# Diagonal mask on VectorE, half steps in a written order, and one-head score units with a four-bank ring in full attention

### What is the reference?

```python
scores = einsum('bhqd,bhkd->bhqk', Q, K) / 4
scores = where(triu(ones, 1), -1e9, scores) * head_gates[:, :, None, None]   # causal
attn = softmax(scores); out = einsum('bhqk,bhkd->bhqd', attn, V) @ wo.T + bo
...
scores = einsum('bnqd,bnkd->bnqk', q, k) / 16                                 # full
out = einsum('bnqk,bnkd->bnqd', softmax(scores), v)
```

### Which lines change?

- Causal stage: the mask on the diagonal block of the maxima's scores is no longer added by two small matmuls; VectorE adds it from a constant (`C.above`) while it takes the maximum (`tensor_tensor_reduce`).
- The `masked` sums are two matmuls of 512 columns instead of eight of 128.
- The maxima keep their sign (the rows they are multiplied by hold -1 instead of 1).
- The order of each half step is written out, one letter an item (m = smax, u = unit, U = unit with its two sides swapped, p = values_in, s = shift, k = masked, t = ctx, j = project, v = values, r = turn, o = out, c = combine, w = weight, e = evacuate).
- Full stage: a unit is one head (512 columns) instead of two (1024); the scores have three banks instead of four, the ring four instead of three.

```diff
-NB = 3
+RING = {True: 3, False: 4}
+SCORES = {True: 4, False: 3}
...
+ORDER = {
+    True: (
+        "cwUmUmmsktjmjmmpmUmmUjmmpmmUmujrmUmuooppe",
+        "cwmmUmummsumummupmUmmUpmmkmumUtpmummupmmUmUmmpmumummpmmumuvmmvppe",
+        "cwummUmmsmUmmmpmkmummtmumupmUmUppe",
+        "cwUmmmsUmmmkUmmumpmumumtpmmUUmpmmUmUmpmmUmmuprmmUmumpmmoummpmuope"),
+    False: (
+        "cmmuummuumumumpuummustuumumpmmmuuujummmpmumumupuummumpuumujjmuumumpmuumjumummppe",
+        "cuumummuumsummumupmuumtummupmumuumpmuummupmuummuvumummupummmuupumumumvmuummppe",
+        "cuummmuuumsmmuuumpumummupmuumumumumpummmuupmuummumupuuummtmumumpmuuupummmmpe",
+        "cuuummumuummumspumummmuupumumuummumpmmuumupumummupmmumuuumtummupmumuumumpmpe"),
+}
...
+        "u": [("unit", kt, hp, side) for kt in range(key_tiles(causal, j)) for hp in range(2)
+              for side in ([(0, 1)] if causal else [(0,), (1,)])],
...
-        ps_s = ctx.enter_context(nc.psum_tensor(tag + "ps_s", [P, 2, 2, HALF], F32))
+        ps_s = ctx.enter_context(nc.psum_tensor(tag + "ps_s", [P, SCORES[causal], HALF], F32))
-        ps_m = ctx.enter_context(nc.psum_tensor(tag + "ps_m", [P, NB, HALF], F32))
+        ps_m = ctx.enter_context(nc.psum_tensor(tag + "ps_m", [P, plan.ring, HALF], F32))
...
                     mm = nc.tensor.matmul(o[:, 0:keys], q_rows(s, KS, b3, t // TH, hp, i * P, P),
-                                          k_rows(s, KS, b3, hp, c * HALF, keys), start=True, stop=not diagonal)
-                    if diagonal:
-                        mm = block_mask(o[:, keys - P:keys], s, C.block2_qk)
+                                          k_rows(s, KS, b3, hp, c * HALF, keys), start=True, stop=True)
...
-                    for i in range(TH):
-                        t = (arg % 2) * TH + i
-                        flat = lambda a: a[:, arg // 2, t].rearrange("p h c -> p (h c)")
-                        nc.tensor.matmul(o[:, i * P:(i + 1) * P], C.tri[:], flat(v), start=True, stop=False)
-                        mm = nc.tensor.matmul(o[:, i * P:(i + 1) * P], C.ones[:], flat(vsum), start=False, stop=True)
+                    tiles = slice(arg % 2 * TH, (arg % 2 + 1) * TH)
+                    flat = lambda a: a[:, arg // 2, tiles].rearrange("p t h c -> p (t h c)")
+                    nc.tensor.matmul(o, C.tri[:], flat(v), start=True, stop=False)
+                    mm = nc.tensor.matmul(o, C.ones[:], flat(vsum), start=False, stop=True)
...
-                        if not (isinstance(n, int) and n < 2):
-                            pe.wait_ge(S["exp_done"], n - 1)
+                        if not (isinstance(n, int) and n < AHEAD):
+                            pe.wait_ge(S["exp_done"], n + 1 - AHEAD)
...
-                        nc.scalar.activation(pt[:, kt % 2, hp, :, lo:HALF], ps_s[:, hp, :, lo:HALF],
+                        s, k = min(sides), len(sides)
+                        bank = score_bank(part, pos, hp, s)
+                        nc.scalar.activation(pt[:, kt % 2, hp, s:s + k, lo:HALF], ps_s[:, bank:bank + k, lo:HALF],
                                              ACT.Exp).then_inc(S["exp_done"], 1)
...
-                    nc.vector.tensor_reduce(part_max[:, js % 2, 2 * s + hp, i, c:c + 1], o[:, 0:keys], AX_X,
-                                            ALU.max, negate=True).then_inc(done, 1)
+                    dst = part_max[:, js % 2, 2 * s + hp, i, c:c + 1]
+                    if causal and t // TH == c:
+                        dve.sem_inc(S["dve_passed"], 1)
+                        diagonals += 1
+                        nc.vector.tensor_tensor_reduce(junk[:, diagonals % 4, 0:keys], o[:, 0:keys],
+                                                       C.above[:, HALF - keys:HALF], 1.0, LOWEST, ALU.add, ALU.max,
+                                                       dst).then_inc(done, 1)
+                    else:
+                        nc.vector.tensor_reduce(dst, o[:, 0:keys], AX_X, ALU.max).then_inc(done, 1)
```

More of the change, by code:

```diff
@@ L35 @@
 BLOCKED = -1.0e30
+LOWEST = -3.0e38
 HP = 8
@@ L213, in _ @@
             sp.wait_ge(step, 6)
-            halves = [(C.ident2, C.identb), (C.block2_qk, C.block_qk), (C.block2_kq, C.block_kq)]
+            halves = [(C.ident2, C.identb), (C.block2_kq, C.block_kq)]
             for dst, src in halves:
@@ L240, in _ @@
             keep(C.tri[:], C.ones[:], ALU.is_gt, 0.0, [[-1, P]], 0, 1).then_inc(step, 1)
-            keep(C.block_qk[:], C.zerosb[:], ALU.is_ge, BLOCKED, [[-1, P]], 0, 1).then_inc(step, 1)
+            nc.gpsimd.memset(C.above[:, 0:HALF - P], 0.0)
+            keep(C.above[:, HALF - P:HALF], C.zerosb[:], ALU.is_ge, BLOCKED, [[-1, P]], 0, 1).then_inc(step, 1)
             keep(C.block_kq[:], C.zerosb[:], ALU.is_ge, BLOCKED, [[1, P]], 0, -1).then_inc(step, 1)
@@ L370 @@
 TAIL = 3
[L371 to L375, removed]
+ORDER = {
+    True: (
+        "cwUmUmmsktjmjmmpmUmmUjmmpmmUmujrmUmuooppe",
+        "cwmmUmummsumummpmUmmUpmmkmumUtpmummupmmUmUmmpmumummpmmumuvmmvppe",
+        "cwummUmmsmUmmmpmkmummtmumupmUmUppe",
[6 more added lines that the diff above has]
+}
 def maxima_order(causal, j):
@@ L388, in halfstep @@
 def halfstep(causal, j, first, last):
[L392 to L446, removed]
@@ L447, in halfstep @@
-    order.append(("step", "evacuate", j, "act"))
+    bank = lambda kind, arg, who: ("bank", kind, arg, who)
+    half = 0 if j == 3 else 1
+    streams = {
+        "c": [] if last and j == 3 else [("step", "combine", (j + 1) % 4, "dve")],
+        "w": [] if last and j == 3 else [("step", "weight", (j + 1) % 4, "act")],
+        "s": [] if last and j == 3 else [bank("shift", (j + 1) % 4, "act")],
+        "m": [] if last and j >= 2 else [bank("smax", x, "dve") for x in maxima_order(causal, j + 2)],
+        "k": [] if first and j == 0 else [bank("masked", (j - 1) % 4, "dve")],
+        "t": [] if first and j == 0 else [bank("ctx", (j - 1) % 4, "dve")],
+        "j": [] if last else [bank("project", (qk, h), "act") for qk in range(2) for h in range(2)],
+        "v": [] if last else [bank("values", h, "dve") for h in range(2)],
+        "r": [] if first and j == 0 else [bank("turn", half, "act")],
+        "o": [] if first and j == 0 else [bank("out", (half, c), "dve") for c in range(2)],
+        "u": [("unit", kt, hp, side) for kt in range(key_tiles(causal, j)) for hp in range(2)
+              for side in ([(0, 1)] if causal else [(0,), (1,)])],
+        "p": [("values_in", kt) for kt in range(key_tiles(causal, j))],
+        "e": [("step", "evacuate", j, "act")],
+    }
@@ L448, in halfstep @@
+    order = []
+    for letter in ORDER[causal][j]:
+        rest = streams[letter.lower()]
+        if rest:
+            x = rest.pop(0)
+            order.append(x[:3] + (x[3][::-1],) if letter == "U" else x)
+    assert not any(streams[x] for x in ORDER[causal][j].lower())
     return order
@@ L457, in __init__ @@
         self.causal = causal
+        self.ring = RING[causal]
         proj = [("bank", "project", (qk, h), "act") for qk in range(2) for h in range(2)]
@@ L504, in bank_of @@
     def bank_of(self, part, pos):
-        return (self.count(part, "bank", pos) - self.count(part, "bank")) % NB
+        return (self.count(part, "bank", pos) - self.count(part, "bank")) % self.ring
     PRIOR = {"first": "start", "loop": "loop", "last": "loop", "end": "last"}
@@ L569, in attention_phase @@
         nmx = sb("nmx", [P, QH, TH])
-        nmax = sb("nmax", [P, 2, QH, TH])
+        rmax = sb("rmax", [P, 2, QH, TH])
         nsplit = sb("nsplit", [P, 2, 2, PARTS, QH // 2 * TH])
@@ L573, in attention_phase @@
         if causal:
+            junk = sb("junk", [P, 4, HALF], BF16)
             vsum = sb("vsum", [P, 2, T, QH, SLOT])
-            cpos = sb("cpos", [P, 2, QH, TH])
+            cneg = sb("cneg", [P, 2, QH, TH])
             wlog = sb("wlog", [P, 4, QH, TH])
@@ L592, in attention_phase, with n_in_tile, score_bank @@
         NU, NV = (plan.count("loop", n) // STEP for n in ("unit", "values_in"))
-        assert NU == 2 * NV
+        UK = NU // NV
+        AHEAD = SCORES[causal] * UK // 4
         def units_upto(u, j):
-            return u * NU + 2 * sum(key_tiles(causal, i) for i in range(j + 1))
+            return u * NU + UK * sum(key_tiles(causal, i) for i in range(j + 1))
         def first_col(j, kt):
             return max(0, kt * P - (j % 2) * HALF) if causal else 0
+        def n_in_tile(sides):
+            return 0 if len(sides) == 2 else sides[0]
+        def score_bank(part, pos, hp, s):
+            if causal:
+                return 2 * hp + s
+            first = {"loop": 1, "last": NPAIR - TAIL}.get(part, 0)
+            return (first * NU + plan.count(part, "unit", pos)) % SCORES[causal]
         def over_parts(eng, each):
@@ L741, in k_rows, with block_mask @@
                 return kst[s * ROWS:s * ROWS + rows, buf, hp, at:at + n].bitcast(F32R)
-            def block_mask(o, s, block2):
+            def block_mask(o, s):
```

(52 more changed lines are left out.)

11 lines of the change are left out of this document (5 added, 6 removed).

### Where does the old version spend its time?

How to read it: one execution, slowest core, us unless ns; L and a number is a source line. 1 busy time by engine, 2 the same in 40 slices (tenths; PEclk the granted TensorE clock), 3 DMA queues, 4 the chain that set the end, 5 groups by cost and what they waited for, 6 DMA issues and landing times. The chain is left out here.

```text
span 4559.4 us, 81356 instructions
## 1 busy us (share of the span) xinstructions
PE 3842.4 (84%) x24088; PEld 2017.8 (44%) x24088; DVE 2903.8 (64%) x6364; ACT 2140.2 (47%) x2789; POOL 828.2 (18%) x1031
## 2 busy tenths in 40 slices
PE   2389989989999999948827999999999999998597
PEld 1255555555555555536523333333333333332364
DVE  5355555555555555577455777777777777775773
ACT  3144444434434444444231666566566566667442
POOL 2111111111111111026501111111111111110354
PEclk8589999999989999979956999999999999999798
DMA  4431212222211223013223322121222221130134
GB/s 138 96 61 61 61 61 77 65 60 67 67 60 62 61 65 70 2 59 98 80 91 76 62 65 67 60 64 61 61 65 66 60 65 60 60 60 16 60 114 126
DMA packets 148975, 310.83 MB, mean 68 GB/s; under 512 B 36324, under 2 KB 76136, under 8 KB 142440
## 3 DMA queue, kind: packets, MB, share of 16 engines
q1 hardware_dynamic: 136296, 272.26, 21.2%
q0 software_dynamic: 12288, 33.57, 2.6%
HBM read 185.97 MB, written 117.45 MB: 67 GB/s over the span
## 5 line engine op out<-in xcount | busy, mean ns | idle before, releaser
L937 DVE TENSOR_REDUCE b_part_max<-b_ps_m 128x1 f32<-128x512 f32 x2048 | 1287.2, 684 | 331.0 <-PE b_ps_m L781 330.2
L877 ACT ACTIVATE b_pt<-b_ps_s 128x1024 f32<-128x1024 f32 x1024 | 997.8, 1026 | 413.1 <-PE b_ps_s L837 409.8
L937 DVE TENSOR_REDUCE a_part_max<-a_ps_m 128x1 f32<-128x512 f32 (+3 forms) x1536 | 776.7, 551 | 394.5 <-PE a_ps_m L746 250.8
L877 ACT ACTIVATE a_pt<-a_ps_s 128x1024 f32<-128x1024 f32 (+3 forms) x768 | 601.5, 808 | 626.6 <-PE a_ps_s L746 378.9
L781 PE MATMUL b_ps_m<-b_kst,b_qst 48*128 48x512 f32 x2048 | 735.8, 483 | 72.2 <-DVE b_part_max L937 33.3
L781 PEld LDWEIGHTS b_ps_m<-b_kst,b_qst 48*128 48x128 f32 x2048 | 313.2, 190 | 682.9 <-DVE b_part_max L937 492.9
L781 PE MATMUL a_ps_m<-a_kst,a_qst 48*128 48x512 f32 (+3 forms) x1536 | 538.9, 439 | 65.8 <-DVE a_part_max L937 22.9
L837 PE MATMUL b_ps_s<-b_qst,b_kst 50*128 50x512 f32 x2048 | 515.1, 437 | 71.0 <-ACT b_pt L877 58.0
L856 PE MATMUL b_ps_c<-b_pt,b_v 128*32 128x512 f32 x4096 | 560.3, 620 | 0.1
L837 PE MATMUL a_ps_s<-a_qst,a_kst 50*128 50x512 f32 (+3 forms) x1536 | 455.5, 448 | 92.0 <-DMA a_qst<-a_mparts 61.9
L781 PEld LDWEIGHTS a_ps_m<-a_kst,a_qst 48*128 48x128 f32 x1536 | 251.7, 193 | 378.7 <-DVE a_part_max L937 164.2
(11 more groups left out here) (179 smaller groups left out, 4870.5 us busy)
## 6 DMA issues: line engine op xcount, KB each, us to landing
a_qst<-a_q_scratch SPq DMA_DIRECT2D x384, 64.0 KB, 2.9
a_kst<-a_k_scratch SPq DMA_DIRECT2D x192, 128.0 KB, 3.3
b_qst<-b_q_scratch SPq DMA_DIRECT2D x384, 64.0 KB, 2.9
b_kst<-b_k_scratch SPq DMA_DIRECT2D x192, 128.0 KB, 3.2
ht_scratch<-n_hts SPq DMA_DIRECT2D x16, 1024.0 KB, 3.9
a_ht<-ht_scratch SPq DMA_DIRECT2D x16, 1024.0 KB, 4.8
b_ht<-ht_scratch SPq DMA_DIRECT2D x16, 1024.0 KB, 4.9
xs<-in_x SPq DMA_DIRECT2D x8, 1024.0 KB, 5.4
```

The source lines that it names most:

```text
L877: nc.scalar.activation(pt[:, kt % 2, hp, :, lo:HALF], ps_s[:, hp, :, lo:HALF], ACT.Exp).then_inc(S["exp_done"], 1)
L937: nc.vector.tensor_reduce(part_max[:, js % 2, 2 * s + hp, i, c:c + 1], o[:, 0:keys], AX_X, ALU.max, negate=True).then_inc(done, 1)
```

### What were the times without the change?

| | us |
|---|---|
| median of 3 runs (4543.48 to 4549.99) | 4544.66 |
| profiled execution: its time | 4561.16 |
| profiled execution: span of the trace | 4559.4 |
| TensorE matmul (PE) busy | 3842.4 (84%) |
| TensorE weight load (PEld) busy | 2017.8 (44%) |
| VectorE (DVE) busy | 2903.8 (64%) |
| ScalarE (ACT) busy | 2140.2 (47%) |
| GpSimd (POOL) busy | 828.2 (18%) |

### Did it help?

Run time went down by 5.0%.

The changed kernel takes 4320.66 us (median of 4 runs, 4315.18 to 4327.5) against 4547.32 us of the kernel before beside it (4543.48 to 4565.4). The ratio is 0.9495, 95% interval 0.9463 to 0.9526: about 5% faster, 227 us.

What follows compares the result with a forecast made beforehand. Both attention stages were taken as bound by TensorE. From 4545 us, 200 less (causal) and 60 less (full) gave 4285, put at 4265 us for opposite row halves side by side in the causal stage; range 4110 to 4400.

Steps and rivals of the forecast that it cites:

- removed TensorE work sized as the causal gain: Causal stage: masks off TensorE about 130 us less, wide sums 130 us less; 260 becomes about 200 us.
- the prices of the sums: Causal masked sums: narrow 0.25 us, wide 0.49 us; 4.0 against 2.0 us per half step, times 64: 130 us less.
- four banks let pairs start together: Full stage, maxima's matmuls: four ring banks instead of three, 0.30 us each instead of 0.35, 100 us over 2048.
- ScalarE's extra work: Full stage: two exponentials of 512 columns 1.19 us against 1.026; ScalarE gains 168 us, about 40 us shows as waits.
- VectorE has room for the mask: Causal stage: VectorE adds the mask while reducing; even 0.1 us more for each of 1024 stays inside its slack.
- the early shift eats part of the causal gain: Causal stage: bank waits and the earlier shift eat some of the gain; 260 becomes about 200 us.
- The way to slower that was named: Full stage: three score banks put ScalarE's 168 us on the path; causal: early shift leaves 80 us gain; about 4630 us.

### Why was the prediction right and wrong?

The time came within the stated range (4110 to 4400 us), 56 us above the value given (4265), and the direction was right. The reasons given for it were right in kind for the full stage and mostly wrong for the causal one. That the sum came near is in part luck: the causal stage was to gain 220 us and gained 150, the full one was to gain 60 and gained 93.

**Main cause.** The gain comes from products of the two row halves of TensorE running side by side more often. The score products (queries by keys, for the maxima and for the units) use 48 or 50 rows, so two can run at once, one on each half. The time in which only one product was in flight (the lone time) fell from 235 to 132 us in the causal stage and from 291 to 154 us in the full one, while the stages fell by 150 and 93 us. Of the causal 150 us, 123 are busy time of these products (729 to 606 us); of the full stage's 93 us, 60 are (899 to 838), and 43 are idle time of TensorE that went (118 to 75). With the causal order alone put back to the old rule, the causal stage rose from 1546.7 to 1687.4 us (1697.1 before the change) and the lone time to 239 us. With the full stage's order alone put back, that stage rose from 1637.3 to 1983.1 us (1730.7 before) and its lone time to 394 us; with its ring alone put back to three banks, to 1740.6 and 237 us. That the order and the banks cause the gain is shown by these runs; that it passes through products that meet is read from the busy times, which moved with them. The Trainium skill, "TensorEngine Tiling (Array Packing)", section Key Properties, says that different tiles of the array can execute matmuls in parallel; the trace agrees: in the changed full stage pairs of products start within 0.01 us of each other and take 0.39 to 0.50 us each, six of them in 0.98 us.

**Step that failed: removed TensorE work sized as the causal gain.** The prediction priced the masks at 130 us and the wide sums at 130 us, 200 net, and gave the reordering some 20 us. With the masks put back on TensorE the causal stage took 29 us more; with the narrow sums put back, 8 us more, within the difference between equal stages. With the work still removed but the old order, the stage was 9.7 us shorter than before the change. The written order and the wide sums, with the masks still on TensorE, gave 121 us (1697.1 to 1576.1). The 150 us were close to the forecast 200 for another reason than the one given. A stage in which an engine is busy 92% of the time does not get shorter by the busy time of what is removed from it: of the masks' 270 us of busy time only 28 us had no other matmul in flight, and some of what was saved came back as a lower clock.

**Step that failed: the prices of the sums, and no price for the clock.** A narrow execution was priced at 0.25 us and a wide one at 0.49, from busy time over count (0.29 for the narrow one, with something off for overlap). From each start to the next matmul's start, the narrow ones of the kernel before held TensorE for 0.18 us each (186 us in the stage), as the two matmuls of a sum overlap, and the wide ones for 0.68 (171 us): 15 us less, not 130. Part of the wide ones' price is the lower clock: those with the triangular constant had a median of 1061 ns, where the shortest was 592. The clock's answer to lighter work was not in the sum at all: with the masks on TensorE the causal stage was granted 0.92, without them 0.90, by an estimate (length times clock) 29 us given back of 58. In the full stage 0.98 became 0.95, so by the same estimate 1730.7 x 0.98 = 1696 us of full clock became 1555: some 141 us saved, 93 seen.

**Step that held in kind: four banks let pairs start together.** The prediction gave a fourth bank in the maxima's ring 100 us. Without that bank the full stage lost 103 us, and waits of weight loads for a bank that VectorE still read were 300 instead of 143 us. That the two sizes agree is luck: the 100 us were to come from the maxima's products alone, 0.05 us each, and these went from 0.351 to 0.338 us, some 27 us for 2048. The gain appears in both kinds together: a maximum's product now meets a unit's. Whether the one-head units are needed for it is not shown: two-head units, four score banks and a ring of three under the written order gave 1695.7 us, one-head units with a ring of three 1740.6, and no run changed the units alone.

**Term mis-sized: ScalarE's extra work.** Two exponentials of 512 columns were priced at 2 x 0.595 us against one at 1.026, 168 us in all, 40 of it as waits. ScalarE's busy time in the stage rose by 69 us (1070.27 to 1139.15), because exponentials that follow at once overlap: two records of 0.602 us end to end take 1.09 us. The Trainium skill, "ScalarE: Activation LUTs", section What ACT_TABLE_LOAD costs, puts the overlap of back-to-back activations at about 93 ns; here it is 2 x 0.602 - 1.09 = 0.11 us.

**Step that held: VectorE has room for the mask.** Up to 0.1 us for each of 1024 reductions was allowed, about 100 us; the causal stage's VectorE work rose by 15.5 us, 957.03 against 941.54 with the masks on TensorE.

**Step that came in part: the early shift eats part of the causal gain.** The wait of TensorE's matmuls for the shift's DMA did not grow (61.9 us before, 56.6 after). But TensorE now waits ahead of the shift's own matmul, for VectorE and GpSimd, 27.3 us in the stage, where it did not wait before. The prediction set 60 us aside for this and for bank waits. The rows of the changed kernel (engine, tile, line, releaser: us, times, longest us):

```profile
PE a_ps_m L777 <- DVE a_part_max L932: 12.1, 9, 1.5
PE a_ps_m L777 <- DVE a_part_max L936: 11.3, 15, 0.8
PE a_ps_m L777 <- POOL a_nsplit L1063: 3.9, 4, 1.2
```

**The way to slower that was named is borne out in part.** Three score banks were feared to put ScalarE on the path, at 4630 us. One-head units with three score banks in the old order took 4665 us. The units' weight loads waited 394.8 us for ScalarE there, but also 323.7 us in the changed kernel, so these waits alone do not make the difference: the time with one product in flight was 394 against 154 us, and the granted clock 0.90 against 0.95. The written order is what avoided it.

**What stays open.** Which places in the causal order let the products meet. It is not the swapped sides: without them the stage took 1550.0 us, the lone time 129 us. It is not the summed wait for ring banks either, which was 236 us by the old rule and 211 us by the new order. Nor is it the number of columns that each row half has to take: counted half by half, the old order needs 3% more, and the stage was 9% longer with it. The place of the shift, of the sums and of the values' matmuls was not tried apart.

### What carries over to other kernels?

Where matmuls use half of the rows or fewer, TensorE's busy time is not its load: measure how long only one half has a product in flight, for all kinds of products together, and look for what keeps the second one waiting, which may be a bank still being read. Judge units, banks and order together; here the same banks and units gave 93 us less with one order and 252 us more with another. And when light work is taken off a busy TensorE, read the granted clock of the stretch before and after, since part of the saving can go there.

### What did the runs show of the hardware?

At one place of the causal stage a short wait of TensorE is followed by a stretch at half clock, and what stands there pays nearly double. The view by stretch of the changed kernel (window, its length, busy us of PE, PEld, DVE, ACT and POOL, the granted clock, DMA), four stretches of its causal stage:

```profile
1022.00:1025.50 3.50, 3.39 (x31) 2.00 (x29) 3.10 (x8) 0.77 (x2) 0.00 (x0) 1.00 0.01 2
1025.50:1028.90 3.40, 1.95 (x26) 1.11 (x24) 1.91 (x10) 1.44 (x3) 0.42 (x2) 1.00 0.02 5
1028.90:1032.30 3.40, 3.40 (x5) 1.49 (x6) 0.63 (x4) 1.40 (x3) 0.00 (x0) 0.50 0.01 4
1032.30:1035.70 3.40, 3.40 (x12) 1.54 (x11) 1.99 (x5) 0.55 (x1) 2.49 (x5) 1.00 0.02 4
```

And what TensorE ran there, in order of time:

```profile
1028.89 0.10 PEld L777 LDWEIGHTS a_ps_m<-ident,a_nsplit 128*32 128x32 f32 x1 [1.64 <-POOL a_nsplit L1063]
1028.90 0.39 PE L777 MATMUL a_ps_m<-ident,a_nsplit 128*32 128x128 f32 x1 [1.45 <-DVE a_part_max L932]
1029.24 2.07 PE L790 MATMUL a_ps_m<-a_v,tri 128*128 128x512 f32 x2
```

TensorE's matmuls stand still for 1.45 us before the shift is turned: the weight load waits until GpSimd has split the maxima, and the matmul, by the profile, for a bank that VectorE still reads. In the next stretch TensorE is busy throughout at a clock of 0.50, and the wide sums, which the order puts right there, take 2.07 us for two where the shortest one takes 0.592. That the wait brought the clock down is read from this one place and was not tested by itself. It is not the only thing that can: with the causal order put back to the old rule, TensorE does not wait ahead of the shift, and the wide sums still had a median of 1061 ns.
